# Means and variances of three streams by wide operations, inverse deviations by logarithm and exponential on ScalarE

### Which function is being tuned?

```python
def _layernorm(x, axis=-1, eps=1e-05):
    m = jnp.mean(x, axis=axis, keepdims=True)
    v = jnp.var(x, axis=axis, keepdims=True)
    return (x - m) / jnp.sqrt(v + eps)
...
h = jnp.maximum(_layernorm(x, axis=-1), 0.0)
x = x + _L0_gnn_ref(h, edge_index, ...)
h = jnp.maximum(_layernorm(x, axis=-1), 0.0)
x = x + _L1_gnn_ref(h, edge_index, edge_attr_64, ...)
h = jnp.maximum(_layernorm(x, axis=-1), 0.0)
x = x + _L2_gnn_ref(h, edge_index, edge_type_8, ...)   # (x - mu) * rsqrt(var + eps) * gamma + beta
h = jnp.maximum(_layernorm(x, axis=-1), 0.0)
x = x + _L3_gnn_ref(h, edge_index, ...)                # relu of a normalised mean over heads, + x
```

### What does the change do?

Mean and variance of a group of 128 values come from two halves, as the statistics operation leaves them: mean and sum of squared deviations of each half. Before, an aggregation for each group combined them, twelve in a turn. Now the statistics of the three streams lie beside each other in one tile, and five operations on 12 columns make twice the mean and 128 times the variance of all. The square root on ScalarE becomes a logarithm, and an exponential of minus half of it, also on ScalarE, gives the inverse deviation in place of VectorE's reciprocal. This is done in the dense streams, in the statistics between stages, in the relations' normalisation and in the last stage. One table set is loaded by hand at the start.

```diff
     def dense_dve_first(dve, ph, j, k):
...
-        if scaled_by_act(ph) and ok2:
-            rstd2()
-        if ok4:
-
-            dve.wait_ge(d_sg, d4 + 1)
-            dve.reciprocal(SM["r3"][:, s4, :], SM["sg"][:, s4, :]).then_inc(d_r3, 1)
-        if ok6:
-            rstd5()
+                last = dve.bn_stats(BNB[:, n % 2, g, :], X[s0][:, g, 0:F])
         if scaled_by_act(ph) and ok2:
             dve.wait_ge(d_r2, d2 + 1)
-            dve.scalar_tensor_tensor(SM["nm2"][:, s2, :], MV["u"][:, s2, :, 0], -1.0, SM["r2"][:, s2, :],
+            dve.scalar_tensor_tensor(SM["nm2"][:, s2, :], SUM2[:, (n - 1) % 4, G:2 * G], -0.5, SM["r2"][:, s2, :],
                                      ALU.mult, ALU.mult).then_inc(d_nm2[ph], 1)
...
         if not scaled_by_act(ph) and ok2:
+            dve.tensor_scalar(UM[:, 0:G], SUM2[:, (n - 1) % 4, G:2 * G], 0.5, None, ALU.mult).then_inc(d_um, 1)
+            dve.wait_ge(d_um, d2 + 1)
...
         if ok0 or ok1 or ok3:
-            dve.wait_ge(d_bn, d0 + 1)
-        if ok0:
-            for g in range(G):
-                last = dve.bn_aggr(MV["x"][:, s0, g, :], BN["x"][:, s0 % 2, g, :])
-            last.then_inc(d_agx, 1)
+            dve.wait_ge(d_bn, n + 1)
+            bn = BNB[:, n % 2, part, :]
+            dve.tensor_tensor(DIF[:, part], bn[:, :, 1], bn[:, :, 4], ALU.subtract)
+            dve.tensor_tensor(SUM2[:, n % 4, part], bn[:, :, 1], bn[:, :, 4], ALU.add).then_inc(d_sums, 1)
+            dve.tensor_tensor(SQS[:, part], bn[:, :, 2], bn[:, :, 5], ALU.add)
+            dve.wait_ge(d_sums, n + 1)
+            dve.scalar_tensor_tensor(QS[:, part], DIF[:, part], F / 4.0, DIF[:, part], ALU.mult, ALU.mult).then_inc(d_dif, 1)
+            if ok0:
+                dve.tensor_scalar(SM["nm1"][:, s0, :], SUM2[:, n % 4, 0:G], -0.5, None, ALU.mult).then_inc(d_nm1, 1)
+            dve.wait_ge(d_dif, n + 1)
+            dve.tensor_tensor(VAR[:, n % 4, part], QS[:, part], SQS[:, part], ALU.add).then_inc(d_var, 1)
         if ok1:
-            for g in range(G):
-                last = dve.bn_aggr(MV["u"][:, s1, g, :], BN["u"][:, s1 % 2, g, :])
-            last.then_inc(d_agu, 1)
-        if ok3:
-            for g in range(G):
-                last = dve.bn_aggr(MV["3"][:, s3, g, :], BN["3"][:, s3 % 2, g, :])
-            last.then_inc(d_ag3, 1)
-        if ok0:
-            dve.wait_ge(d_agx, d0 + 1)
-            dve.tensor_scalar(SM["nm1"][:, s0, :], MV["x"][:, s0, :, 0], -1.0, None, ALU.mult).then_inc(d_nm1, 1)
-        if not scaled_by_act(ph) and ok2:
-            rstd2()
-        if ok1:
-            dve.wait_ge(d_agu, d1 + 1)
-            dve.scalar_tensor_tensor(SM["s2"][:, s1, :], MV["x"][:, s1, :, 1], EPS, MV["u"][:, s1, :, 1],
+            dve.wait_ge(d_var, n + 1)
+            dve.scalar_tensor_tensor(SM["s2"][:, s1, :], VAR[:, (n - 1) % 4, 0:G], EPS, VAR[:, n % 4, G:2 * G],
                                      ALU.mult, ALU.add).then_inc(d_s2, 1)
...
     def dense_act_rest(act, ph, j, k):
...
         if ok3:
-            act.wait_ge(d_ag3, d3 + 1)
-            act.activation(SM["sg"][:, s3, :], MV["3"][:, s3, :, 1], ACT.Sqrt, bias=epsc[:, 0:1]).then_inc(d_sg, 1)
+            act.wait_ge(d_var, d3 + 4)
+            act.activation(SM["sg"][:, s3, :], VAR[:, (d3 + 3) % 4, 2 * G:3 * G], ACT.Ln, scale=1.0 / F, bias=epsc[:, 0:1]).then_inc(d_sg, 1)
...
+        if ok3:
+            act.wait_ge(d_sg, d3 + 1)
+            act.activation(SM["r3"][:, s3, :], SM["sg"][:, s3, :], ACT.Exp, scale=-0.5).then_inc(d_r3, 1)
+        if ok1:
+            act.wait_ge(d_sd2, d1 + 1)
+            act.activation(SM["r2"][:, s1, :], SM["sd2"][:, s1, :], ACT.Exp, scale=-0.5).then_inc(d_r2, 1)
+        if ok5:
+            act.wait_ge(d_sd5, d5 + 1)
+            act.activation(SM["r5"][:, s5, :], SM["sd5"][:, s5, :], ACT.Exp, scale=-0.5).then_inc(d_r5, 1)
...
     def stats(l):
...
-                    link(dve.reciprocal(RSD[:, :], b))
...
-                    act.activation(STAT[1], STAT[1], ACT.Sqrt, bias=epsc[:, 0:1]).then_inc(std_out, 1)
+                    act.activation(STAT[1], STAT[1], ACT.Ln, bias=epsc[:, 0:1]).then_inc(logs, 1)
+                    act.wait_ge(logs, side + 1)
+                    act.activation(RSD[:, :], STAT[1], ACT.Exp, scale=-0.5).then_inc(std_out, 1)
```

More of the change, by code:

```diff
@@ L142, in program @@
     IT = sb("IT", [P, 8], F32)
-    MV = {n: sb(f"MV{n}", [P, 4, G, 2], F32) for n in "xu3z"}
-    BN = {n: sb(f"BN{n}", [P, 2, G, 6], F32) for n in "xu3z"}
+    MV = {n: sb(f"MV{n}", [P, 4, G, 2], F32) for n in "z"}
+    BN = {n: sb(f"BN{n}", [P, 2, G, 6], F32) for n in "z"}
+    BNB = sb("BNB", [P, 2, 3 * G, 6], F32)
+    SUM2, VAR = (sb(n, [P, 4, 3 * G], F32) for n in ("SUM2", "VAR"))
+    DIF, SQS, QS, UM = (sb(n, [P, 3 * G], F32) for n in ("DIF", "SQS", "QS", "UM"))
     SM = {n: sb(f"SM{n}", [P, 4, G], F32) for n in ("nm1", "s2", "sd2", "r2", "nm3", "sg", "r3", "sd5", "r5", "ss5", "nm2")}
@@ L363, in _ @@
         def _(act):
+            act.preload_act_table_set("natural_log_exp_and_others")
             act.wait_ge(v, 2)
@@ L416, in program @@
     d_ld = [lasting(f"dense_x_loaded{i}") for i in range(4)]
-    (d_bn, d_sq, d_agx, d_agu, d_ag3, d_nm1, d_u, d_s2, d_sd2, d_r2, d_t, d_xb, d_x3,
+    (d_bn, d_sq, d_sums, d_dif, d_var, d_um, d_nm1, d_u, d_s2, d_sd2, d_r2, d_t, d_xb, d_x3,
      d_nm3, d_u3, d_sg, d_pt, d_ut, d_q, d_r3, d_xh, d_sd5, d_r5, d_o, d_out) = (lasting(f"dense_{n}") for n in
-        ("stats", "q_squares", "x_moments", "u_moments", "x3_moments",
+        ("stats", "q_squares", "sums_of_halves", "squared_differences", "variances", "u_means",
          "neg_mean1", "u", "var2", "std2", "rstd2", "t", "xb", "x3", "neg_mean3", "u3", "std3", "transposed",
@@ L486, in dense_dve_first @@
         ok4, d4, s4, q4 = at(ph, j, 4, k)
[L488 to L494, removed]
+        n = NCH * ph + j + 4 * k
+        part = slice(0 if ok0 else G if ok1 else 2 * G, 3 * G if ok3 else 2 * G if ok1 else G)
         def scale5():
@@ L509, in dense_dve_first @@
             for g in range(G):
-                last = dve.bn_stats(BN["u"][:, s1 % 2, g, :], UU[s1][:, g, :])
+                last = dve.bn_stats(BNB[:, n % 2, G + g, :], UU[s1][:, g, :])
         if ok0:
@@ L513, in dense_dve_first @@
             for g in range(G):
-                last = dve.bn_stats(BN["x"][:, s0 % 2, g, :], X[s0][:, g, 0:F])
-        if scaled_by_act(ph) and ok2:
-            rstd2()
-        if ok4:
-            dve.wait_ge(d_sg, d4 + 1)
-            dve.reciprocal(SM["r3"][:, s4, :], SM["sg"][:, s4, :]).then_inc(d_r3, 1)
-        if ok6:
-            rstd5()
+                last = dve.bn_stats(BNB[:, n % 2, g, :], X[s0][:, g, 0:F])
         if scaled_by_act(ph) and ok2:
             dve.wait_ge(d_r2, d2 + 1)
-            dve.scalar_tensor_tensor(SM["nm2"][:, s2, :], MV["u"][:, s2, :, 0], -1.0, SM["r2"][:, s2, :],
+            dve.scalar_tensor_tensor(SM["nm2"][:, s2, :], SUM2[:, (n - 1) % 4, G:2 * G], -0.5, SM["r2"][:, s2, :],
                                      ALU.mult, ALU.mult).then_inc(d_nm2[ph], 1)
@@ L529, in dense_dve_first @@
             for g in range(G):
-                last = dve.bn_stats(BN["3"][:, s3 % 2, g, :], X3[s3][:, g, :])
+                last = dve.bn_stats(BNB[:, n % 2, 2 * G + g, :], X3[s3][:, g, :])
         if ok0 or ok1 or ok3:
@@ L534, in dense_dve_first @@
             dve.wait_ge(d_r3, d4 + 1)
-            dve.scalar_tensor_tensor(SM["nm3"][:, s4, :], MV["3"][:, s4, :, 0], -1.0, SM["r3"][:, s4, :],
+            dve.scalar_tensor_tensor(SM["nm3"][:, s4, :], SUM2[:, (n - 1) % 4, 2 * G:3 * G], -0.5, SM["r3"][:, s4, :],
                                      ALU.mult, ALU.mult).then_inc(d_nm3, 1)
@@ L539, in dense_dve_first @@
         if not scaled_by_act(ph) and ok2:
+            dve.tensor_scalar(UM[:, 0:G], SUM2[:, (n - 1) % 4, G:2 * G], 0.5, None, ALU.mult).then_inc(d_um, 1)
+            dve.wait_ge(d_um, d2 + 1)
             for g in range(G):
-                last = dve.scalar_tensor_tensor(UU[s2][:, g, :], UU[s2][:, g, :], MV["u"][:, s2, g, 0:1],
+                last = dve.scalar_tensor_tensor(UU[s2][:, g, :], UU[s2][:, g, :], UM[:, g:g + 1],
                                                 g2b[:, :], ALU.subtract, ALU.mult)
@@ L688, in dense_act_rest @@
             act.wait_ge(d_s2, d1 + 1)
-            act.activation(SM["sd2"][:, s1, :], SM["s2"][:, s1, :], ACT.Sqrt, bias=epsc[:, 1:2]).then_inc(d_sd2, 1)
+            act.activation(SM["sd2"][:, s1, :], SM["s2"][:, s1, :], ACT.Ln, scale=1.0 / F, bias=epsc[:, 1:2]).then_inc(d_sd2, 1)
         if ok5:
             act.wait_ge(d_sq, d5 + 1)
-            act.activation(SM["sd5"][:, s5, :], SM["ss5"][:, s5, :], ACT.Sqrt, bias=epsc[:, 0:1],
+            act.activation(SM["sd5"][:, s5, :], SM["ss5"][:, s5, :], ACT.Ln, bias=epsc[:, 0:1],
                            scale=1.0 / F).then_inc(d_sd5, 1)
+        if ok3:
[7 more added lines that the diff above has]
```

(17 more changed lines are left out.)

### Where does the old version spend its time?

How to read it: one execution, slowest core, us unless ns; L and a number is a source line. 1 busy time by engine, 2 the same in 40 slices (tenths; PEclk the granted TensorE clock), 3 DMA queues, 4 the chain that set the end, 5 groups by cost and what they waited for, 6 DMA issues and landing times. The chain is left out here.

```text
span 3985.6 us, 48159 instructions
## 1 busy us (share of the span) xinstructions
PE 2801.5 (70%) x8712; PEld 1347.0 (34%) x8712; DVE 3014.2 (76%) x11838; ACT 2179.3 (55%) x6749; POOL 2539.9 (64%) x2318
## 2 busy tenths in 40 slices
PE   1565651554699983666677777888888599379997
PEld 1222220211244431444344443444444333134443
DVE  3344435666599987999899998999999433589997
ACT  0222220122488873888788885777777455123333
POOL 1777770566567752666677776777777477147777
PEclk9888885555799996888777788999999699689998
DMA  2999992777455543766655544555555255289996
GB/s 72 266 280 276 276 274 94 188 192 186 113 160 163 163 146 95 214 211 210 183 156 153 156 140 138 160 160 161 163 162 162 74 164 160 85 274 327 326 325 228
DMA packets 742417, 741.12 MB, mean 186 GB/s; under 512 B 98065, under 2 KB 530610, under 8 KB 742116
## 3 DMA queue, kind: packets, MB, share of 16 engines
q1 hardware_dynamic: 698212, 650.88, 53.2%
q0 software_dynamic: 43904, 87.17, 8.8%
HBM read 486.78 MB, written 254.11 MB: 186 GB/s over the span
## 5 line engine op out<-in xcount | busy, mean ns | idle before, releaser
L707 PE MATMUL Q<-WW,U3T 128*128 128x256 f32 x1568 | 490.1, 467 | 0.0
L773 POOL DMA_INDIRECT ARENA<-T,IDX x392 | 390.2, 995 | 127.3 <-issue 103.9
L606 POOL TENSOR_TENSOR X<-X,be2b 128x512 f32<-128x512 f32 x196 | 237.0, 1209 | 266.3 <-ACT UU L676 176.4
L707 PEld LDWEIGHTS Q<-WW,U3T 128*128 128x128 f32 x1568 | 343.7, 230 | 151.2 <-issue 98.5
L887 DVE TENSOR_TENSOR X<-X,c0b 128x512 f32<-128x512 f32 x196 | 136.1, 695 | 298.1 <-DMA X<-in_x_dram 296.7
L1539 POOL DMA_INDIRECT T<-ARENA,ENDN x196 | 196.9, 1004 | 210.2 <-DVE ARENA L1481 154.4
L643 ACT ACTIVATE U<-X,SMnm,SMr 128x128 f32<-128x128 f32 x784 | 320.4, 481 | 0.0
L901 DVE BATCH_NORM_STATS2 STS<-ARENA 128x6 f32<-128x128 f32 x784 | 169.5, 279 | 166.5 <-DMA ARENA<-T,IDX 166.5
L773 POOL DMA_INDIRECT ARENA<-in_x_dram,SRC x196 | 203.7, 1039 | 143.1 <-POOLq L98 77.3
L1712 PE MATMUL BK<-ARENA,W2T 128*128 128x512 f32 x392 | 220.8, 669 | 103.8 <-DVE ARENA L1830 103.8
L965 PE MATMUL BK<-ident,ARENA 128*128 128x128 f32 x588 | 105.0, 308 | 260.3 <-DMA ARENA<-in_x_dram,GDST 227.9
(11 more groups left out here) (267 smaller groups left out, 7867.9 us busy)
## 6 DMA issues: line engine op xcount, KB each, us to landing
ARENA<-AL SPq DMA_DIRECT2D x296, 256.0 KB
T<-X SPq DMA_DIRECT2D x196, 258.0 KB, 3.6
ARENA<-T SPq DMA_DIRECT2D x196, 258.0 KB
X<-T SPq DMA_DIRECT2D x196, 258.0 KB
T<-X SPq DMA_DIRECT2D x196, 256.0 KB, 3.1
X<-in_x_dram SPq DMA_DIRECT2D x195, 256.0 KB, 5.8
out_dram<-O SPq DMA_DIRECT2D x195, 256.0 KB, 2.7
T<-ARENA SPq DMA_DIRECT2D x98, 258.0 KB
```

The costliest lines, as they stand in the source:

```text
L606: pool.tensor_tensor(x, x, be2b[:, :].unsqueeze(1).broadcast_to([P, G, F]), ALU.add).then_inc(d_xb, 1)
L707: last = te.matmul(Q[:, g, :], U3T[s5 % 2][:, g * P:(g + 1) * P], WW3[:, :], start=False, stop=g % 2 == 1)
L773: pool.indirect_dma_start(out=SR[b][:, g, :], out_offset=None, in_=source, in_offset=bass.IndirectOffsetOnAxis(ap=index[:, c * G + g:c * G ...
```

### How fast was the old version?

| what | value |
|---|---|
| median of 3 runs | 3986.57 us (3982.47 to 3986.75) |
| profiled execution | 3987.35 us, span 3985.6 us |
| VectorE busy in the span | 3014.2 us (76%) |
| ScalarE busy | 2179.3 us (55%) |
| TensorE busy | 2801.5 us (70%) |
| GpSimd busy | 2539.9 us (64%) |
| aggregations L548, L552, L556 | 784 each, 154, 148 and 148 ns |
| square roots L680, L689, L692 | 196 each, 287 ns |
| table loads on ScalarE | 7 of 1283 ns |
| wide square root L1196 | 8 of 457 ns |

### What was predicted before the run?

The prediction took VectorE to bound the kernel where the change acts, with TensorE as full beside the first dense layer. Its terms summed to 48 us gained, cut to 40 for new hand-overs: 3946 us, range 3910 to 3988.

### What happened to the run time?

Slower: a run takes 5.0% more time than it did.

| | before | after |
|---|---|---|
| median | 3986.66 us (3982.47 to 4003.86, 4 runs) | 4189.38 us (4187.45 to 4191.45, 4 runs) |
| ratio, 95% interval | | 1.0501 (1.0479 to 1.0524) |
| span of the profiled execution | 3985.6 us | 4189.7 us |
| VectorE busy | 3014.2 us | 3186.9 us |
| VectorE instructions | 11838 | 9834 |

The account below looks back on a forecast made before the run.

Parts of the forecast that it names:

- VectorE as the bound of the messages and relation stages: Relation stage: VectorE busy 98.64 of 100 us, ScalarE 75; second edge stage (messages): VectorE 99.5, ScalarE 89.
- the price of the added operations: Each chunk: five 12-column operations, 0.07 us apart, three waits of about 0.36 us; 1.2 us against 1.3 replaced.
- The 0.68 us of the relation stage's negative mean of u: Relation chunk on VectorE: 0.68 us probably freed, since the mean's factor would come long finished from ScalarE.
- The reciprocal of the relations' own normalisation: Relation stage: this reciprocal goes too, part of a net gain of up to 0.9 us a chunk.
- Relation stage, forecast 30 us gained: Relation stage: 49 chunks at 0.6 us each, 30 us gained.
- Messages stage, forecast 7 us gained: Second edge stage: ScalarE gets three more small operations and nearly takes over as the bound, so only 7 us gained.
- Beside the second layer's gathers, the first of the four dense stretches, forecast 3 us lost: Beside the first dense layer: an extra mean copy and its wait eat the saving, TensorE holds the time; 3 us lost.
- Gathers of the third layer, forecast 5 us gained: Layer-2 edge stage in the prediction's naming: 5 us gained.
- Between the stages, forecast 9 us gained: Statistics between stages: eight reciprocals of 1.378 us become exponentials of about 0.46, six table loads go; 9 us gained.
- A slower kernel was expected only if ScalarE's added operations stretched the loop from mean to normalised rows: Loop at 87 to 89%: 0.3 us on each of 147 chunks, less the relation gain, about 4000 us; slower 0.12.

### Why was the prediction wrong?

The main cause of the measured outcome: in the messages and relation stages the five wide operations, each with two inputs in SBUF, were put at the place in VectorE's order where GpSimd runs two tensor operations of 1.27 us, and two of the five are held to the end of those, 1.26 us instead of 0.17, while the aggregations at the same place, with one input each, had not been held. In the messages stage the block took 3.03 us where the aggregations, mean and variance had taken 1.24, and the turn went from 7.98 to 11.05 us. The wide operations alone made the kernel 6% slower (4227.2 against 3988.6 us), logarithm and exponential alone changed nothing (ratio 1.001), with the wide block moved 1.1 us forward in VectorE's order the two operations took 0.18 us and the kernel 4082.6 us, and with GpSimd's two operations cut to a quarter (one run, the rest of their work left out) the changed kernel took 3965.5 us instead of 4189.4.

Point by point:

- The prediction took VectorE as the bound of the messages and relation stages, and that was right: it stayed 99.5 and 98.7% busy, and what it lost was lost in full. But its 99% already contained waits for GpSimd, which count as busy, and the prediction didn't look at what lay inside.
- The step that failed is the price of the added operations: three of them were to pay 0.36 us each for the result just ahead of them, as the negative mean's 0.44 us seemed to show, and the block was to cost 1.2 us against 1.3. The sum doesn't come out of its own terms: seven starts of 0.07 us and three waits of 0.36 give 1.57 us, more than the 1.3 that go. And the 0.36 us was misread. The 0.44 us was no wait for a result of VectorE's own. The negative mean began at 2714.74 and ended at 2715.18, and GpSimd's multiplication ended at 2713.88 + 1.27 = 2715.15. So, too, the other negative mean of the relation stage, 0.68 us from 2711.44, ended at 2712.12, with GpSimd's addition L1882 at 2710.90 + 1.20 = 2712.10. What both showed was a wait for GpSimd, and the prediction had no term for it. GpSimd's timeline before:

```profile
2710.90 1.20 POOL L1882 TENSOR_TENSOR ARENA<-ARENA,be2b 128x512 f32<-128x512 f32 x1
2713.88 1.27 POOL L621 TENSOR_TENSOR UU<-UU,g2b 128x512 f32<-128x512 f32 x1 [1.78 <-ACT UU L654]
```

- A wait for an own result is small: in the third layer's gathers, where nothing holds the block, the wide operations start 0.09 us apart, the variance 0.12 us after the operation ahead of it, and the one that reads the variance 0.20 us after that. The block costs 0.78 us there, less than forecast, and 3.03 us in the messages stage, where GpSimd is in the way.
- The 0.68 us of the relation stage's negative mean of u was to be freed, as its factor would come from ScalarE. It became 0.88 us: with the three reciprocals gone VectorE reached it sooner after GpSimd's start, at 2806.36 us, and it was held to the same kind of end (2807.24 beside 2806.04 + 1.18 = 2807.22). From the first reciprocal, or from this operation, to the next statistics it is 0.81 us before (2711.24 to 2712.05) and 0.81 after (2806.36 to 2807.17). The reciprocal of the relations' own normalisation went the same way: with it 0.28 us to the next statistics (2709.40 to 2709.68), without it 0.27 (2804.53 to 2804.80).
- Relation stage, forecast 30 us gained: the relation products stretched from 677.7 to 742.3 us, 1.35 us a turn. The block costs 2.95 us instead of 1.24 there (2809.04 to 2811.99; 2713.92 to 2715.16), and 0.31 us come back because an addition that GpSimd had held before is free of it after (L1813, 989 ns; now L1808, 692 ns). Messages stage, forecast 7 us gained: 137 us lost (527.1 us from the first to the last of its 49 scans instead of 390.0). Two more operations fell into GpSimd's time there once the turn had shifted, the copy and the addition of x, together about 1.5 us a turn.
- Beside the second layer's gathers, the first of the four dense stretches, forecast 3 us lost: the dense steps stretch over 450.4 us instead of 448.8. Right in direction and about in size. Gathers of the third layer, forecast 5 us gained: about 7 us lost, with VectorE waiting 26.6 us in 330 for the inverse deviation from ScalarE. The move to ScalarE is what costs there: this stretch took 453.8 us before, 459.7 with logarithm and exponential alone and 455.6 with the wide operations alone, in one profile each.
- Between the stages, forecast 9 us gained: the two sides of the statistics follow each other after 4.2 us instead of 5.2 (a step of VectorE's at 641.8 and 647.0 us before, at 645.3 and 649.5 after); if each of the eight sides gained so, that is an estimated 8 us, and it didn't show in the stretch between the relations and the last stage, which grew by 4 us. The last stage, for which nothing was counted, became 10.8 us shorter; with the wide operations alone it stayed at 441.1 us, so that this gain too is the logarithm and exponential's.
- A slower kernel was expected only if ScalarE's added operations stretched the loop from mean to normalised rows, at about 4000 us. Logarithm and exponential alone, at 3990.9 us, show that this loop was no danger by itself: 6 us lost in the third layer's gathers stand against 7 gained in the last stage. The danger was in the pairing of VectorE and GpSimd, which the prediction did not have.

The page "SBUF — State Buffer" of the Trainium skill, section "Who interferes with whom", states this rule: two SBUF inputs on VectorE against a GpSimd operation that reads SBUF, and the order of issue decides who blocks. The traces agree with it: VectorE's differences, issued 0.05 us behind GpSimd's multiplication, took 1.26 us instead of 0.17; in the kernel with the block moved, GpSimd's addition, issued 0.05 us behind one of VectorE's, took 1.76 us instead of 1.27; and the aggregations, which have one input, ran through GpSimd's multiplication in 0.07 us apiece.

### What carries over to other kernels?

Before replacing many small instructions by few, look at what the other engine on the same memory path does at that moment: here a VectorE instruction with two SBUF inputs, issued behind a GpSimd tensor operation, cost what was left of GpSimd's though it worked on 4 or 12 columns only, and two operations of 12 columns cost more (2.4 us from start to start) than twelve aggregations (0.82 us). A duration well above the same operation's minimum can be a wait in disguise: lay the other engine's timeline beside it and compare the ends before calling it a dependence. And an order that avoids one such wait has to be checked for what it delays: moving the block 1.1 us forward removed both waits but kept 94 us of the 201 lost (4082.6 us, beside 3988.6 before and 4189.4 after).

### What was not expected of the hardware?

- A copy of 4 columns with a single input took 1.05 us beside GpSimd's addition to x, 0.14 us in the same stage before, where it came at another moment, and in the kernel before a multiplication of 4 columns by a constant took 0.44 us in the messages and relation stages and 0.14 in the two others. Two inputs are not needed for the wait. The page "VectorE: DVE Perf Modes" of the Trainium skill, section "Mode 2×_2P — use both read ports for one tensor", has a mode for a copy or a multiplication by a constant in SBUF in which each read port streams one half of the same tensor; these durations agree with that.
- One operation between two held ones, the sum L540, passed in 0.17 us at the moment where GpSimd went from one instruction to the next (1804.12 us). GpSimd's second instruction (L611) takes 1.31 us in the median of 104, where the same one took 1.27 before. So it is in nearly every turn: the median of the sums is 167 ns in the messages stage, while a few were held for up to 1.30 us, and then the squares behind them passed (1881.48 us: 1.30, then 0.16). How VectorE gets one instruction in between is not shown.
- The scalings of the output, which read Q from PSUM and one row set from SBUF, were never held: at most 352 ns before and after, of 784. In the kernel with the block moved four of them ran straight through GpSimd's multiplication (1804.20 to 1805.32 us, GpSimd's from 1804.34 to 1805.60), and none of 784 took over 353 ns.
